# Moving four rectified row scalings from ScalarE to GpSimd in the middle node stage of a graph network

## The diff under test

The four pieces of the step `norm` are taken out of ScalarE's stream, where each was one activation (Relu with a scale for each row). GpSimd now makes each in one two-operation instruction, a product with the row's scale and a maximum with 0. In its stream they stand in edge step s, for unit s - 5, behind the four gathers of unit s and ahead of the four scatters of unit s - 7. The waits move along (the inverse norms, and the transposes of two units earlier, which free the buffer). The helper `gather_and_scatter` is written out in place for that; its gathers, scatters and waits stay as they were.

```diff
--- before.py
+++ after.py
@@ -1359,7 +1359,49 @@
 
                 @block.gpsimd
                 def _(pool):
-                    gather_and_scatter(pool, q, raw, out_rows, R4, T45, ["sum"], LATE, ("sidx", "rows", "half"))
+                    limit = pool.to_reg(bound)
+
+                    def body(t):
+                        for s in range(ES):
+                            t.value(q["idx"], s)
+                            t.value(q["sum"], s - 4)
+                            t.value(q["inv"], s - 5)
+                            t.value(q["tr"], s - 7)
+                            for name in ("sidx", "rows", "half"):
+                                t.value(q[name], s - LATE)
+                        for s in range(ES):
+                            if t.valid(s):
+                                pool.wait_ge(s_tp, 4)
+                                t.passed(q["idx"], s)
+                                t.passed(q["sum"], s - 4)
+                                for j in range(G):
+                                    nc.gpsimd.indirect_dma_start(
+                                        raw[:, s, j, :], None, R4[:, :],
+                                        bass.IndirectOffsetOnAxis(ap=idx_g[:, s, j:j + 1], axis=0)).then_inc(q["gath"][s], 16)
+                            u = s - 5
+                            if t.valid(u):
+                                pool.wait_ge(s_tp, 4)
+                                t.passed(q["inv"], u)
+                                t.passed(q["tr"], u - 2)
+                                for j in range(G):
+                                    last = nc.gpsimd.tensor_scalar(rows(e_norm[:, u % 2, :])[:, j, :], rows(e_sum[:, u % 4, :])[:, j, :],
+                                                                   e_inv[:, u % 4, j:j + 1], 0.0, ALU.mult, ALU.max)
+                                last.then_inc(q["norm"][u], 1)
+                            u = s - LATE
+                            if t.valid(u):
+                                pool.wait_ge(s_tp, 4)
+                                t.passed(q["sidx"], u)
+                                t.passed(q["rows"], u)
+                                t.passed(q["half"], u)
+                                for j in range(G):
+                                    nc.gpsimd.indirect_dma_start(
+                                        T45[:, :], bass.IndirectOffsetOnAxis(ap=idx_s[:, u % 4, j:j + 1], axis=0),
+                                        out_rows[:, u % 4, j, :], None,
+                                        bounds_check=limit, oob_is_err=False).then_inc(q["scat"][u % 4], 16)
+
+                    turns(pool, ES, E_UNITS, body, lag=LATE)
+                    for s in range(ES):
+                        pool.wait_ge(q["scat"][s], q["scat"].base[s] + 64 * in_slot(E_UNITS, ES, s))
 
                 @block.sync
                 def _(sp):
@@ -1494,14 +1536,6 @@
                                 t.passed(q["ntr"], n)
                                 t.passed(q["nlin"], n - 2)
                                 nc.scalar.copy(n_xT[:, n % 2, :], ps[4][:, :]).then_inc(q["ncp"][n], 1)
-                            u = half(h, 7)
-                            if u is not None and te.valid(u):
-                                te.passed(q["inv"], u)
-                                te.passed(q["tr"], u - 2)
-                                for j in range(G):
-                                    last = nc.scalar.activation(rows(e_norm[:, u % 2, :])[:, j, :], rows(e_sum[:, u % 4, :])[:, j, :], ACT.Relu,
-                                                                scale=e_inv[:, u % 4, j:j + 1])
-                                last.then_inc(q["norm"][u], 1)
                             u = half(h, 9)
                             if u is not None and te.valid(u):
                                 te.passed(q["tr"], u)
```

## The computation

```python
def _L2_gnn_ref(x, src, dst, W_pool, b_pool, W_self1, W_neigh1, b1, W_self2, W_neigh2, b2):
    n = x.shape[0]
    ones = jnp.ones(src.shape[0], dtype=x.dtype)
    deg = jax.ops.segment_sum(ones, dst, num_segments=n)[:, None]
    hp = jax.nn.relu(x @ W_pool + b_pool)
    mx = jax.ops.segment_max(hp[src], dst, num_segments=n)
    mx = jnp.where(deg > 0, mx, 0.0)
    h = x @ W_self1 + mx @ W_neigh1 + b1
    h = h / jnp.maximum(jnp.linalg.norm(h, axis=1, keepdims=True), 1e-12)
    h = jax.nn.relu(h)
    sm = jax.ops.segment_sum(h[src], dst, num_segments=n)
    mean = sm / jnp.maximum(deg, 1.0)
    h2 = h @ W_self2 + mean @ W_neigh2 + b2
    return jax.nn.relu(h2)
...
x = _layernorm(x + _L0_gnn_ref(...), axis=-1)
x = _layernorm(x + _L1_gnn_ref(...), axis=-1)
x = _layernorm(x + _L2_gnn_ref(...), axis=-1)
x = _layernorm(x + _L3_gnn_ref(...), axis=-1)
```

## Where the time went without the edit

| | |
|---|---|
| time, median of 3 | 8074.65 us (8067.21 to 8077.23) |
| the profiled execution's own time | 8087.15 us |
| span of the profile | 8085.5 us |
| granted TensorE clock, mean | 0.895 |
| busy over the whole span | PE 5730.4 us (71%), DVE 5132.6 us (63%), ACT 4325.1 us (53%), POOL 5651.2 us (70%) |
| pieces of the changed step, first and last start | 3490.1 and 4843.2 us |

### One profiled run, no edit

One profiled execution on the slowest core, in us unless ns is written; L12 is line 12 of the kernel. 1 busy time (PEld: TensorE's weight loads), 2 busy tenths in 40 slices (PEclk: granted clock), 3 DMA queues, 4 the chain that ended last, 5 costly groups with the idle time before them and its releaser, 6 DMA issues. The chain is left out here.

```text
span 8085.5 us, 145599 instructions
## 1 busy us (share of the span) xinstructions
PE 5730.4 (71%) x31574; PEld 4031.4 (50%) x31574; DVE 5132.6 (63%) x14004; ACT 4325.1 (53%) x10294; POOL 5651.2 (70%) x4924
## 2 busy tenths in 40 slices
PE   0222226778777768877777787888867777799998
PEld 0222225556666546655555565666633333455554
DVE  1212223444444447777777776777777787799999
ACT  0000001225444446678888897888843333377777
POOL 0777777777777777656666654444457777799999
PEclk9855558999989989999999999999989999899999
DMA  9888875679999968888888888888832333344443
GB/s 312 316 283 290 292 273 175 206 218 340 326 328 338 326 221 293 284 272 261 271 268 276 274 266 292 308 307 309 307 100 85 93 95 93 99 148 146 146 147 121
DMA packets 1312683, 1921.79 MB, mean 238 GB/s; under 512 B 170061, under 2 KB 633905, under 8 KB 1312400
## 3 DMA queue, kind: packets, MB, share of 16 engines
q1 hardware_dynamic: 1100230, 1472.67, 54.3%
q0 software_dynamic: 150528, 289.36, 12.2%
q10 hardware_dynamic: 61690, 157.43, 5.3%
HBM read 1036.71 MB, written 929.98 MB: 243 GB/s over the span
## 5 line engine op out<-in xcount | busy, mean ns | idle before, releaser
L682 POOL DMA_INDIRECT T<-hop_rows,idx_s x784 | 882.8, 1126 | 420.6 <-issue 214.7
L673 POOL DMA_INDIRECT hop_raw<-R,idx_g x784 | 816.0, 1041 | 423.1 <-issue 353.9
L1656 POOL DMA_INDIRECT layer_raw<-R,idx_g x392 | 447.7, 1142 | 547.0 <-issue 537.4
L793 PE MATMUL ps<-ident,first_raw 128*128 128x128 f32 x392 | 109.1, 433 | 811.0 <-DMA first_raw<-in_x_dram,idx_g 811.0
L673 POOL DMA_INDIRECT first_raw<-in_x_dram,idx_g x392 | 419.0, 1069 | 229.6 <-issue 123.8
L814 ACT COPY first_xt<-ps 128x512 f32<-128x512 f32 x98 | 57.4, 586 | 975.2 <-PE ps L793 975.2
L2140 POOL TENSOR_TENSOR inv_root<-f_var,minus_half 128x12 f32<-128x12 f32 x204 | 478.2, 2344 | 57.0 <-DVE f_var L2281 57.0
L1894 POOL DMA_INDIRECT T<-att_rows,idx_s x392 | 432.5, 1103 | 121.8 <-issue 117.9
L841 DVE COPY first_rows<-row_place 128x16 f32 (+1 forms) x98 | 18.2, 186 | 785.3 <-PE ps L800 785.3
L1885 POOL DMA_INDIRECT s_h<-xa,idx_t x392 | 389.3, 993 | 178.7 <-issue 126.8
L649 POOL DMA_INDIRECT edges_raw<-R,idx_g x392 | 418.1, 1067 | 128.4 <-issue 106.4
(11 more groups left out here) (302 smaller groups left out, 20218.9 us busy)
## 6 DMA issues: line engine op xcount, KB each, us to landing
T<-fill SPq DMA_DIRECT2D x196, 512.0 KB
T<-fill ACTq DMA_DIRECT2D x196, 512.0 KB
hop_na<-T SPq DMA_DIRECT2D x392, 256.0 KB
layer_nag<-T SPq DMA_DIRECT2D x196, 512.0 KB
T<-fill ACTq DMA_DIRECT2D x196, 264.0 KB
hop_nag<-T SPq DMA_DIRECT2D x196, 264.0 KB
f_ag<-T SPq DMA_DIRECT2D x196, 264.0 KB
R<-edges_rows SPq DMA_DIRECT2D x196, 256.0 KB, 4.3
```

Source lines behind the costliest of these rows:

```text
L673: nc.gpsimd.indirect_dma_start(raw[:, s, j, :], None, from_table[:, :], bass.IndirectOffsetOnAxis(ap=idx_g[:, s, j:j + 1], axis=0)).then_i ...
L682: nc.gpsimd.indirect_dma_start(to_table[:, :], bass.IndirectOffsetOnAxis(ap=idx_s[:, u % 4, j:j + 1], axis=0), rows_out[:, u % 4, j, :], None,
L1656: nc.gpsimd.indirect_dma_start(raw[:, s, j, :], None, R5[:, :], bass.IndirectOffsetOnAxis(ap=idx_g[:, s, j:j + 1], axis=0)).then_inc(q["ga ...
```

## Expected

The prediction took ScalarE to set the pace most of the time in the changed stage. Of 1.29 us relief a unit, 0.4 us over 98 units would reach the time: 8075 - 39 = 8036 us, range 7970 to 8100.

## Timing with the edit

The kernel now needs 0.67% more time.

| | before | after |
|---|---|---|
| time, median | 8070.93 us (8062.48 to 8077.23) | 8123.05 us (8117.69 to 8134.69) |
| ratio | | 1.0067, 95% interval 1.005 to 1.0085 |
| span of the profile | 8085.5 us | 8133.1 us |
| granted TensorE clock, mean | 0.895 | 0.883 |

The change costs 52 us. In these two executions, whose times differ by 47.5 us (8087.15 and 8134.69), the stage itself is 59 us longer, as its first addition of VectorE starts 14 us earlier in the kernel after (3461.6 against 3475.9 us).

What follows compares the result with a forecast made beforehand.

Steps and rivals of the forecast that it cites:

- ScalarE sets the pace most of the time: Changed stage: ScalarE busiest, 1224 of 1370 us; taking the four pieces off it could gain at most 126 us.
- Four pieces take 1.3 to 2 us a unit on GpSimd: GpSimd's stream: expected length of the four moved pieces with their starts, from 128x512 passes of 1.26 and 1.67 us.
- The work fits GpSimd's 3 us of real waits: GpSimd's idle 5.4 us a unit, less about 2.4 us DMA spacing, holds the pieces but is mostly used up.
- TensorE's transposes start perhaps 2 us later, and its 2.9 us wait for VectorE can absorb that: Pieces come behind a gather of four DMAs; TensorE's wait just behind, 2.9 us a unit, can take the delay.
- Of the 1.29 us of relief 0.4 us a unit reach the time, as GpSimd takes over: Period of an edge unit: GpSimd or the loop's end limits the gain to 39 us over 98 units.
- The way to the other side: Pieces over 0.6 us each, or late ones delaying TensorE and scatters' rows: 0.5 us a unit more, 8124 us; slower 0.24.

## Afterwards

### Why the prediction was wrong

It forecast 8036 us and a gain of 39; the change made the kernel slower by 52 us (8070.9 to 8123.1, ratio 1.0067).

**The main cause.** The four pieces are too long on GpSimd and stand at a late place in its stream, and TensorE, and through it ScalarE, wait for them. With the same instructions moved ahead of the four gathers, the kernel took 8069.1 us, the time of the kernel before: the place alone accounts for the 52 us. With one product over 128x512 (1.06 us) in the same late place for the four pieces (3.2 us) it took 8077.6 us, so the size (with the change of operation that came with it) is worth nearly as much. With both mended it took 8032.7 us, 0.53% faster than before. As a sum in shares of the kernel before: -0.79% for the relief of ScalarE (no pieces anywhere), +0.48% for GpSimd's work (the same pieces made for nobody), +0.98% for waiting for them, together +0.67%. The two mends sum to more than the loss because behind both lies the gain of 0.79% that the relief brings.

**ScalarE sets the pace most of the time: right as far as it was tested.** It was busy 1224 of 1370 us in this stage. With the pieces taken away and made nowhere (the transposes then read unscaled, unrectified sums) the kernel took 8009.5 us, 59 us less. Of the 126 us removed from its stream the prediction credited 39; 59 were there to be had, and moving the pieces to GpSimd took back more than that.

**Four pieces take 1.3 to 2 us a unit on GpSimd: wrong, and the first step that failed.** They took 3.2 us (0.815 us each on the mean, overlapping a little). The estimate was read from passes over 128x512 that took 1.26 and 1.67 us, as if a quarter of the columns took a quarter of the time; a piece over 128x128 took 709 ns at the median and 702 at the least. The wide product, which does take 1.06 us, shows that the estimate fitted one long instruction and not four short ones. The Trainium skill (GPSIMD Engine Reference, section "Elementwise — side-by-side cycle accounting") gives 4497 ns for a two-input addition of 2048 columns; as an estimate that is 1.12 us for 512 columns, with which the 1.06 us of the wide product agrees, and 0.28 us for 128. The 0.71 us of a piece is two and a half times that, although its operation is another (a scale for each row and a maximum, not a second tensor), so a rate per column does not price a short instruction here. How much of the 0.71 us is the start of an instruction and how much its second operation was not tried.

**The work fits GpSimd's 3 us of real waits: wrong by that term.** The prediction took GpSimd's idle time less its spacing, 3.0 us a unit, for room; 3.2 us do not fit it. With four such pieces on GpSimd that nobody waited for, on top of the kernel without pieces, the time rose from 8009.5 to 8046.3 us, and GpSimd showed no idle time but 0.3 us between transfers. That is 37 of the 59 us.

**TensorE's transposes start perhaps 2 us later, and its 2.9 us wait for VectorE can absorb that: wrong, and this cost the most.** From the kernel whose GpSimd pieces nobody waited for (8046.3 us, ratio 0.9969) to the changed kernel (ratio 1.0067) it is 0.98%, 79 us (74 by the medians), for nothing but waiting for the pieces. The slack of 2.9 us was an average. TensorE's transposes waited 67 times in 1100 us (74 units), 194.5 us in all, 2.9 us each and up to 5.7 us. In TensorE's own sum the slack did absorb most of it, as its wait for VectorE fell by 177.5 us. But ScalarE's wait for TensorE's product rose from 103.5 to 232.9 us; with no pieces anywhere it was 168.6, so about half of the rise comes with the pieces. ScalarE is the engine that sets the pace, so a stop upstream of it takes back what it was given; that these stops starve it is read from the order of the waits and was not tested apart. GpSimd, too, had some 40 us of waits ahead of its gathers in 1100 us that were gone when the pieces stood ahead of them. The clock changed as well: behind one stop of 4.8 us the granted clock was 0.50 for 2.8 us and a group of matmuls took 1.91 us for 1.06, and the mean of the stage's middle fell from 0.94 to 0.90. But with the pieces ahead of the gathers it was 0.91 and TensorE's work took the same 11.6 us a unit, and the 52 us were gone, so the clock is not what the place cost.

**Of the 1.29 us of relief 0.4 us a unit reach the time, as GpSimd takes over: half of that, and the waiting was put at nothing.** The relief alone was worth 0.6 us a unit (59/98) and GpSimd's work took back 0.4 (37/98), so 0.2 were left. The waiting for the pieces, for which the sum had no term, then cost 0.8 (79/98).

**The way to the other side was named, 8124 us** (pieces over 0.6 us each, or late ones holding up TensorE and through it the scatters' rows). The pieces took 0.8 us each and held up TensorE. The scatters did not wait for their rows, though: they had 139.3 us of waiting for VectorE's rows before and none after, when GpSimd was busy nearly all the time. That the figure lies 1 us from the measured 8123.05 us is luck, as its 0.5 us a unit was set and not worked out. The case got the smaller chance because a price from another shape was trusted and because an average slack was set against a delay that comes at nearly every unit.

What stays open: with the four pieces ahead of the gathers the kernel is 23 us slower than with pieces that nobody waits for, and with the wide product ahead it is some 21 us (0.26%) slower than the kernel without pieces. The first still shows 136.3 us of waiting at TensorE, perhaps because a full GpSimd runs late on its own; the second shows none, and its 21 us have an uncertainty of nearly as much. One difference stands in its rows: VectorE's copy of the gather indices (128x4) takes 770 ns on the mean instead of 194, 0.6 us of VectorE's time a unit, as the groups by line show (3600 to 4700 us, the kernel before and then the one with the wide product ahead). Whether it is what the 21 us are was not tried.

```profile
L695 DVE COPY idx_g<-src_place 128x4 int32 x77 | 15.0, 194 | 41.1 <-issue 41.1
```

```profile
L695 DVE COPY idx_g<-src_place 128x4 int32 x80 | 61.6, 770 | 34.0 <-issue 34.0
```

### What to carry to other kernels

Price a moved instruction from a row of its own shape on the engine that gets it, not by scaling a longer one; where there is no such row, try one long instruction rather than four short ones, with the rest (here the rectifying) in a pass that exists anyway. Then look where it stands in the new engine's stream: work that another engine waits for goes ahead of work that nobody needs soon, and here VectorE waited 0.2 us in all for a gather of this stage, while TensorE waited for the pieces at 67 of 74 units. A stop on the engine that feeds the busiest one can take back that engine's relief, so set a delay against the slack of each unit, not against the mean.

### What the runs showed of the hardware

GpSimd and VectorE held each other up. The tile view of the pieces of one unit in the changed kernel, 4195 to 4200 us (shortest, median, longest ns):

```profile
L1387 POOL TENSOR_SCALAR hop_norm<-hop_sum,hop_inv x4: 703/720/1632, 4196.1 to 4198.2; 128x128 f32<-128x128 f32 x4
```

The last piece starts at 4198.2 us and takes 1632 ns. The timeline of VectorE in the same kernel at that time:

```profile
4197.93 0.69 DVE L1616 SCALAR_TENSOR_TENSOR hop_nz<-hop_nz,hop_ny 128x512 f32<-128x512 f32 x1
4198.53 0.69 DVE L1639 TENSOR_TENSOR hop_nacc<-hop_nacc,hop_na 128x512 f32<-128x512 f32 x1
```

Both passes read two operands from SBUF and overlap the piece in time; the second ends at 4199.22, after which the piece needs 0.6 us more. The other way round, the kernel with the wide product behind the gathers has this in its tile view, 3600 to 4700 us, and the kernel before has the line under it:

```profile
L1637 DVE TENSOR_TENSOR hop_nacc<-hop_nacc,hop_na x153: 672/681/2236, 3601.5 to 4696.8; 128x512 f32<-128x512 f32 x153
```

```profile
L1605 DVE TENSOR_TENSOR hop_nacc<-hop_nacc,hop_na x154: 673/680/692, 3604.6 to 4695.8; 128x512 f32<-128x512 f32 x154
```

VectorE's addition has the same median and a longest case of 2236 ns instead of 692. One such case in the timelines of that kernel, VectorE and then GpSimd:

```profile
4199.38 2.22 DVE L1637 TENSOR_TENSOR hop_nacc<-hop_nacc,hop_na 128x512 f32<-128x512 f32 x1
```

```profile
4200.00 1.05 POOL L1386 TENSOR_TENSOR hop_norm<-hop_sum,hop_inv 128x512 f32<-128x512 f32 x1
```

The product keeps its usual length, and the addition ends 0.55 us after it. The Trainium skill (SBUF — State Buffer, section "SBUF: two separate sides") tells of a port pair that a GpSimd instruction and a VectorE instruction with two SBUF inputs lock against each other for a whole instruction, the one that starts first holding it. The two traces agree that one of the two stands still: the piece lost about 0.9 us and the addition 1.5 us. On who wins they do not: the addition's record begins 0.62 us before the product's, it is the one held up, and it lost more than the product's 1.05 us. What held it in those first 0.6 us is not shown. In the changed kernel it is a side cost: the mean piece is 815 ns against a median of 709, 0.4 us a unit, and it stayed about the same (827 ns) where the pieces stood ahead of the gathers and the loss was gone.
